# The fourth head's query thirds in the first cross-attention: three DMAs a unit instead of small evacuations

## The chip, the cores and the metric

The kernel runs on one core of one Trainium2 chip. Its time is the device time of one execution in microseconds (us). Engines are named as the profile names them: PE is TensorE's matmul, PEld its weight load, DVE is VectorE, ACT is ScalarE, POOL is GpSimd, and SPq is the DMA queue that SyncE (SP) issues.

## The reference, cut to what matters

Six blocks run one after the other, each adding to a residual `x` of 32 × 64 tokens by 512: a cross-attention, a self-attention, a feed-forward block, a second cross-attention, a second self-attention and a quantised last layer. The change is in the first one:

```python
def _L0_xattn_ref(latents, context, Wq, Wk, Wv, Wo):   # latents: layernorm(x)
    H, KV, HD = (16, 4, 96)                            # 4 query heads share a key/value head
    hidden = jnp.concatenate([context, latents], axis=1)   # 128 + 64 keys for each of 32 batches
    q = (latents @ Wq.T); k = (hidden @ Wk.T); v = (hidden @ Wv.T)
    ...
    scores = jnp.einsum('bkgqd,bksd->bkgqs', q, k) * scale
    attn = jax.nn.softmax(scores.astype(jnp.float32), axis=-1)
    out = jnp.einsum('bkgqs,bksd->bkgqd', attn, v)
    return out.reshape(...) @ Wo.T
```

## The kernel before

Every engine has its own instruction stream, and semaphores join them. A product in near-fp32 precision is made of three bf16 passes (`PASSES`): each operand is kept as a high part (`HI`, written by ScalarE as a bf16 copy) and a low part (`LO`, the rest, written by VectorE as source minus high).

**Units and slots.** The first cross-attention (`X0`, `Cross` with `packed` true) loops over 4 key/value heads (`h`) and 8 groups of 4 batches (`g`, `GB = 4`): 32 units `U`. One unit has six projection fills (`c.fills`: `q 0`, `q 1`, `kl`, `kc`, `vc`, `vl`), then four batches `n`, each with `scores`, `exp`, `norm`, `top` and `pv`, and two output products `out`. The order is written out by hand in `cross_slot`: a unit is four slots `u` = 0 to 3, and work of the next units is put ahead of time. `q 0` and `q 1` of a unit are computed in slots 2 and 3 two units earlier in its numbering (`c.early`), and its first scores (`n` = 0) stand in slot 1 of the unit before, behind the fill `vc`. All engines walk the same list of slots; each takes the steps that concern it, in that order.

**The packed query.** Four heads of 96 columns are 384 = 3 × 128. Three fills of 128 output rows hold one head each in rows 0 to 95, and one third (32 rows) of the fourth head in rows 96 to 127. Fill `q 0` makes two of them in one PSUM bank, `q 1` the last one. The scores want all four heads in rows 0 to 95 of the query buffer `q`, so `packed_io` gives, beside the large piece (96 rows), one small piece of 32 rows for each third, which is written across to rows 32i to 32i+31 of head 3. ScalarE writes the high parts on line 1097 and VectorE the low parts on line 1298: five pieces each a unit, three of them small.

**SyncE's list.** In slot `u` SP issues `cin` (line 857: a quarter of the context for the unit three ahead), in slot 0 also `xin` (line 868: two DMAs, the latents for the unit two ahead), then `top` (line 877: the DMA transpose of one batch's probabilities; it waits on line 873 for GpSimd's `plo_ok`, written on line 990, and on line 876 for `pv_full` of the batch two before), then weight loads. Row steps of the layernorms (lines 833 and 837) are appended to slots of the first and the last head.

**TensorE.** A fill waits for `proj_free`, which VectorE gives when it has evacuated the bank two fills before. The first scores of a unit wait for `proj_free` of the fills `q` and `k`, and for `exp_ok`.

Of the kernel before, what the change touches and what calls it, by code (L numbers as in the profile page):

```python
# [17 lines left out]
ALU = mybir.AluOpType  # L18
# [3 lines left out]
P = 128  # L22
# [4 lines left out]
GB = 4  # L27
# [5 lines left out]
HI, LO = 0, 1  # L33
# [97 lines left out]
def build(nc, a, out, layers=6):  # L131
    ctx = ExitStack()
    with ctx:
# [3 lines left out]
        def sem(name):  # L137
            return ctx.enter_context(nc.semaphore(name))
# [162 lines left out]
        sm = {n: sem(n) for n in names}  # L301
        w_in = [sem("w_in0"), sem("w_in1")]
        xg_in = [sem("xg_in0"), sem("xg_in1")]
        pt_in = [sem("pt_in0"), sem("pt_in1")]
        ctx_in = [[sem(f"ctx_in{par}{k}") for k in range(KC)] for par in range(2)]
        xt_in = [sem(f"xt_in{n}") for n in range(XT)]
# [98 lines left out]
        def q_view(c, par, part):  # L405
            return xb[c].q[0:c.hd, par, part, :].rearrange("p (b h t) -> p b h t", b=GB, h=c.nh)
# [32 lines left out]
        def packed_io(c, m, par, part):  # L439

            n = 1 if m else 2
            ps = proj_ps[m % 2][:, 0:n * GB * L].rearrange("p (h b t) -> p h b t", h=n, b=GB)
            q = q_view(c, par, part)
            io = [(ps[0:c.hd], q[:, :, 2 * m:2 * m + n, :].rearrange("p b h t -> p h b t"))]
            for j in range(n):
                i = 2 * m + j
                io.append((ps[c.hd:P, j], q[32 * i:32 * i + 32, :, 3, :]))
            return io

        def latent_io(c, ps, par, part, b, j):  # L450

# [3 lines left out]
        def cross_slot(c, g, u, last, first=False):  # L455

            order = []

            def put(what, n, ahead=0):
                if what in ("scores", "exp", "norm", "top", "pv"):  # L460
                    ahead, n = divmod(n, GB)
                if not (last and g + ahead >= NG or first and g + ahead < 0):
                    order.append((what, n, g + ahead))
            if g < NG or not last:
                put("cin", u, 3)
                if u == 0:
                    put("xin", 0, 2)
                put("pv", u - c.lag)
                for n, ahead in c.early[u]:
                    put("fill", n, ahead)  # L470
                put("ctx", u, 2)
                put("top", u + 2)
                put("scores", u + 3)
                for n, ahead in c.late[u]:
                    put("fill", n, ahead)
                put("exp", u + 3)
            elif u == 0:
                put("pv", -c.lag)
            if u == c.lag:
                put("out", 1, -1)  # L480
            if u == 2 + c.lag:
                put("out", 0)
            put("norm", u + 3)
            if not last:
                order += [("load", n, NG) for n in c.loads.get((g, u), ())]
                order += [("w", n, NG) for n in c.splits.get((g, u), ())]
            if (g, u) == (0, 1 + c.lag):
                order += [("w", n, 0) for n in c.out_w]
            return order
# [53 lines left out]
        def rows(what, t, s):  # L543
            return (None, what, t, s, 0, 0, 0)

        def each(c, what, U=0, ns=range(KC)):

            return [(c, what, n, U, U % 2, 0, U % NG) for n in ns]

        def opening():  # L550

            first = each(X0, "load", 0, [0, 1]) + each(X0, "cin", 0) + [rows("rest", 0, 0), rows("bz", 0, 0)]
            first += [rows("r1", 0, 0), rows("r1", 1, 0)] + each(X0, "w", 0, [0]) + [rows(k, t, 0) for k in ("r2", "ra", "rp") for t in (0, 1)]
            first += each(X0, "load", 0, [2]) + [rows("r3", 0, 0), rows("r3", 1, 0), rows("r4", 0, 0), rows("r4", 1, 0)]
            first += each(X0, "xin", 0, [0]) + each(X0, "w", 0, [1]) + each(X0, "load", 0, [3]) + each(X0, "ctx", 0) + each(X0, "w", 0, [2])
            first += [rows("r1", 2, 0), rows("r1", 3, 0)] + each(X0, "fill", 0, [0]) + [rows(k, t, 0) for k in ("r2", "ra", "rp") for t in (2, 3)] + each(X0, "fill", 0, [1])
            first += [rows("r3", 2, 0), rows("r3", 3, 0), rows("r4", 2, 0), rows("r4", 3, 0)] + each(X0, "xin", 1, [0]) + each(X0, "cin", 1) + each(X0, "cin", 2)
            first += each(X0, "fill", 0, range(2, X0.nf)) + [rows(k, t, 0) for k, _ in ROWS for t in (4, 5)] + each(X0, "ctx", 1)
            slots = [first] + cross_rest(X0) + cross_head(X0, 0, False, True)
            for t in range(6, NT):  # L560
                for k, later in ROWS:
                    slots[2 * t - 12 + later].append(rows(k, t, 0))
            return slots
# [201 lines left out]
        def _(sp):  # L765
# [83 lines left out]
            def cross(t0, c):  # L849
                def step(what, n, U, par, h, g):  # L850
                    late = not (isinstance(U, int) and U < 2)
                    if what == "cin":
                        if late:
                            sp.wait_ge(sm["ctx_ok"], t0["ctx_ok"] + (U - 1) * KC)
                        elif c is X1:
                            sp.wait_ge(sm["o_full"], T0[F0]["o_full"])
                        sp.dma_start(xb[c].cstage[:, par, n, :], a["ctxT"].rearrange("(k p) t -> p k t", p=P)[:, n, g * (GB * S):(g + 1) * (GB * S)]
                                     ).then_inc(ctx_in[par][n], 16)
                    elif what == "xin":

                        if late:
                            sp.wait_ge(sm["proj_full"], t0["proj_full"] + (U - 1) * c.nf)
                        elif c is X1:
                            sp.wait_ge(sm["proj_full"], t0["proj_full"] - (1 - U) * F0.nf)
                        if isinstance(U, int) and U < NG:
                            rows_ready(c, U)
                        for t in range(GT):
                            sp.dma_start(xg[:, par, t].rearrange("p s k t -> p (s k t)"),
                                         rows_of(c)[g * GT + t].rearrange("p s k t -> p (s k t)")).then_inc(xg_in[par], 16)
                    elif what == "top":  # L870

                        sp.wait_ge(sm["plo_ok"], t0["plo_ok"] + U * GB + (n + 1))
                        sp.sem_inc(sm["pt_go"], 1)
                        if not (isinstance(U, int) and U == 0 and n < 2):
                            sp.wait_ge(sm["pv_full"], t0["pv_full"] + U * GB + (n - 1))
                        sp.sem_inc(sm["pt_go"], 1)
                        sp.dma_start(xb[c].xpT[:, n % 2].rearrange("p j s t -> p (j s) t"),
                                     xb[c].xpb[:, n % 2].rearrange("p j m -> p (j m)"), transpose=True).then_inc(pt_in[n % 2], 16)
                    elif what == "load":
                        chunk_in(c, n, h)  # L880
                return step
# [178 lines left out]
        def _(act):  # L1060
# [8 lines left out]
            def cross(t0, c):  # L1069
                def step(what, n, U, par, h, g):  # L1070
# [12 lines left out]
                    elif what == "fill":  # L1083
# [7 lines left out]
                        if kind == "vl":  # L1091
                            for b, j in halves():
                                src, dst = latent_io(c, proj_ps[n % 2], par, HI, b, j)
                                e = act.activation(dst, src, ACT.Copy)
                        elif kind == "q" and c.packed:
                            for src, dst in packed_io(c, m, par, HI):
                                e = act.activation(dst, src, ACT.Copy)  # L1097
                        else:
                            src, dst = fill_io(c, c.fills[n], par, HI)(proj_ps[n % 2])
                            e = act.activation(dst, src, ACT.Copy, scale=c.scale if kind in ("kc", "kl") else 1.0)  # L1100
# [151 lines left out]
        def _(dve):  # L1252
# [33 lines left out]
            def cross(t0, c):  # L1286
                def step(what, n, U, par, h, g):
                    if what == "w":
                        w_split_lo(dve, c, n, h)
                    elif what == "fill":  # L1290
# [3 lines left out]
                                src, hi = latent_io(c, proj_ps[n % 2], par, HI, b, j)  # L1294
                                e = dve.tensor_tensor(latent_io(c, proj_ps[n % 2], par, LO, b, j)[1], src, hi, ALU.subtract)
                        elif c.fills[n][0] == "q" and c.packed:
                            for (src, hi), (_, lo) in zip(packed_io(c, c.fills[n][1], par, HI), packed_io(c, c.fills[n][1], par, LO)):
                                e = dve.tensor_tensor(lo, src, hi, ALU.subtract)  # L1298
                        else:
                            src, lo = fill_io(c, c.fills[n], par, LO)(proj_ps[n % 2])  # L1300
                            _, hi = fill_io(c, c.fills[n], par, HI)(proj_ps[n % 2])
# [228 lines left out]
        def _(pe):  # L1530
# [11 lines left out]
            def cross(t0, c):  # L1542
# [19 lines left out]
                def step(what, n, U, par, h, g):  # L1562
# [43 lines left out]
                    elif what == "scores":  # L1606

                        if n == 0:
                            pe.wait_ge(sm["proj_free"], 2 + t0["proj_full"] + U * c.nf + c.nqk)
                        if not (isinstance(U, int) and U == 0 and n < 2):  # L1610
                            pe.wait_ge(sm["exp_ok"], t0["exp_ok"] + U * GB + (n - 1))
                        for j in range(c.pairs):
# [279 lines left out]
```

## Time and profile before

| | |
|---|---|
| time, median of 3 runs | 2962.51 us (2961.4 to 2962.9) |
| time of the profiled execution | 2968.21 us |
| its span | 2966.3 us, 77437 instructions |
| PE, PEld busy | 88%, 61% |
| DVE, ACT, POOL busy | 55%, 51%, 52% |
| mean granted TensorE clock | 0.943 |

The span is the time from the first to the last instruction of the profiled execution. A busy share is over the whole span, so it averages the six blocks. The first cross-attention takes roughly the first 750 us.

### The profile page before, as it was taken

Reading aid. Unit: us, or ns where it says so; the run is one execution under the profiler, and the core shown is the slowest. Engines: PE = TensorE matmul, PEld = TensorE weight load, DVE = VectorE, ACT = ScalarE, POOL = GpSimd, SP = SyncE. Lnnn points to the kernel's source line nnn. Section 1 sums busy time; section 2 is a strip of 40 time slices with the busy share of each in tenths; the row PEclk is TensorE's granted clock in tenths of the full one; section 3 lists DMA queues with packets and bytes.
Section 4 is the critical chain, followed back from the end, with each engine's and each line's share of the span. In section 5 each row is a group of like instructions: output and inputs, shape, how many; then the busy total and the mean of one; then the engine's idle time right before and its main releaser. Section 6 shows DMA issues by size and latency. Waiting matters only on the chain.

```text
span 2966.3 us, 77437 instructions
## 1 busy us (share of the span) xinstructions
PE 2597.7 (88%) x31602; PEld 1815.5 (61%) x31602; DVE 1641.1 (55%) x2980; ACT 1513.6 (51%) x3754; POOL 1540.9 (52%) x1468
## 2 busy tenths in 40 slices
PE   4899989988788889998999999999999999866665
PEld 3676767766555556666776677667766676534432
DVE  3655555566678856664334433443333444668887
ACT  3666666666454433325555555555554554534345
POOL 4665555666455546554444444444444555455553
PEclk9999999999899989999999999999999999977877
DMA  6775556667456552334444444343444455433332
GB/s 190 154 157 126 129 118 127 134 154 137 114 110 125 117 120 65 93 83 92 101 101 104 93 86 115 77 106 83 115 86 115 88 110 117 95 79 84 63 64 72
DMA packets 628900, 318.76 MB, mean 107 GB/s; under 512 B 537412, under 2 KB 545476, under 8 KB 628552
## 3 DMA queue, kind: packets, MB, share of 16 engines
q1 hardware_dynamic: 628552, 313.82, 46.9%
q8 instruction: 256, 4.19, 0.6%
q14 instruction: 92, 0.75, 0.1%
HBM read 158.54 MB, written 25.17 MB: 62 GB/s over the span
## 4 chain that ended last, share of the span: by engine, by line
PE 60%; DVE 20%; ACT 7%; issue 6%; DMA 3%; POOL 2%; SPq 1%; ACTq 0%; DVEq 0%
PE bank L1538 54%; PE bank L1635 4%; DVE arena L1390 2%; DVE arena L1385 2%; DVE arena L1395 2%; DMA xg<-xn_scratch 2%; DVE arena L399 2%; DVE arena L1298 2%; ACT arena L1108 1%; ACT arena L1097 1%; DVE arena L1368 1%; ACT arena L383 1%; DVE arena L1378 1%; DVE arena L1309 1%; PE bank L1630 1%
## 5 line engine op out<-in xcount | busy, mean ns | idle before, releaser
L1538 PE MATMUL bank<-arena 128*128 128x512 bf16 (+5 forms) x9216 | 1265.9, 294 | 54.6 <-DVE arena L399 33.3
L1538 PEld LDWEIGHTS bank<-arena 128*128 128x128 bf16 (+2 forms) x9216 | 737.1, 100 | 501.9 <-issue 66.5
L1538 PE MATMUL bank<-xg,arena 128*128 128x256 bf16 (+1 forms) x7200 | 892.1, 283 | 97.6 <-DMA xg<-xn_scratch 50.3
L1538 PEld LDWEIGHTS bank<-xg,arena 128*128 128x128 bf16 (+1 forms) x7200 | 721.6, 103 | 228.0 <-issue 62.2
L983 POOL TENSOR_TENSOR arena<-arena 128x384 f32<-128x384 f32 (+1 forms) x256 | 309.0, 1207 | 516.2 <-DVE arena L1313 515.9
L978 POOL TENSOR_TENSOR arena<-arena 128x512 bf16<-128x512 f32 x256 | 301.9, 1181 | 370.4 <-ACT arena L1082 368.4
L1100 ACT ACTIVATE arena<-bank 128x512 bf16<-128x512 f32 (+2 forms) x320 | 173.8, 544 | 398.8 <-PE bank L1538 397.9
L1108 ACT ACTIVATE arena<-bank,arena 128x192 f32<-128x192 f32 x768 | 313.8, 420 | 98.9 <-DVE arena L1309 95.9
L1305 DVE TENSOR_TENSOR arena<-bank,arena 128x512 bf16<-128x512 f32 (+1 forms) x192 | 127.9, 666 | 273.9 <-ACT arena L1100 273.9
L1121 ACT ACTIVATE arena<-bank 128x192 bf16<-128x192 f32 (+1 forms) x256 | 119.2, 466 | 232.5 <-PE bank L1635 216.3
L1323 DVE TENSOR_TENSOR X<-bank,X 128x512 f32<-128x512 f32 x128 | 88.1, 689 | 267.2 <-PE bank L1538 266.2
L990 POOL TENSOR_TENSOR arena<-arena 128x256 bf16<-128x256 f32 (+1 forms) x256 | 234.5, 916 | 0.0
L1014 POOL TENSOR_TENSOR arena<-arena 128x1024 f32<-128x1024 f32 x64 | 127.5, 1993 | 169.3 <-DVE arena L1397 169.3
L1309 DVE TENSOR_REDUCE arena<-bank 128x2 f32<-128x384 f32 (+1 forms) x256 | 191.7, 749 | 2.0
L1117 ACT ACTIVATE arena<-arena 128x384 bf16<-128x384 f32 (+1 forms) x256 | 172.7, 675 | 25.8 <-POOL arena L983 18.1
L1318 DVE TENSOR_TENSOR arena<-bank,arena 128x192 bf16<-128x192 f32 (+1 forms) x256 | 133.0, 520 | 65.9 <-ACT arena L1121 62.8
L1018 POOL TENSOR_TENSOR arena<-arena 128x1024 bf16<-128x1024 f32 x64 | 137.3, 2146 | 60.2 <-ACT arena L1179 60.2
L1635 PE MATMUL bank<-arena 128*128 128x512 bf16 x640 | 161.2, 383 | 7.3 <-DMA arena<-arena 6.4
L1538 PE MATMUL bank<-arena,xg 128*128 128x128 bf16 (+3 forms) x2112 | 155.6, 229 | 5.9 <-DVE arena L1419 4.3
L1173 ACT ACTIVATE arena<-arena 128x1024 f32<-128x1024 f32 x64 | 67.6, 1056 | 180.6 <-DVE arena L1390 180.6
L1082 ACT ACTIVATE arena<-arena 128x512 bf16<-128x512 f32 x256 | 158.7, 624 | 1.5
L1108 ACT ACTIVATION_READ_ACCUMULATOR arena<-bank,arena 128x1 f32 x768 | 156.5, 204 | 0.0
(136 smaller groups left out, 2879.4 us busy)
## 6 DMA issues: line engine op xcount, KB each, us to landing
arena<-in_ctxT SPq DMA_DIRECT2D x256, 256.0 KB, 3.7
xg<-xn_scratch SPq DMA_DIRECT2D x176, 256.0 KB, 3.7
xn_scratch<-arena SPq DMA_DIRECT2D x80, 256.0 KB, 3.2
wstage<-in_L_xattn_Wq SPq DMA_DIRECT2D x8, 1024.0 KB
wstage<-in_L_xattn_Wo SPq DMA_DIRECT2D x8, 1024.0 KB
arena<-arena SPq DMA_TRANSPOSE x320, 3.7
X<-in_x SPq DMA_DIRECT2D x4, 1024.0 KB, 10.5
out_x<-X SPq DMA_DIRECT2D x16, 256.0 KB, 2.0
```

What stands on the lines that cost most here:

```text
L978: pool.tensor_tensor(xb[c].cT[:, par, LO, n, :], xb[c].cstage[:, par, n, :], xb[c].cT[:, par, HI, n, :], ALU.subtract).then_inc(sm["ctx_ok ...
L983: pool.tensor_tensor(probs[:, n % 2], probs[:, n % 2], rinv[:, n % 2, 0:c.pairs].unsqueeze(2).to_broadcast([P, c.pairs, KEYS]), ALU.mult). ...
L990: pool.tensor_tensor(both[:, :, KEYS + L:2 * KEYS], p32[:, :, 0:S], both[:, :, 0:S], ALU.subtract).then_inc(sm["plo_ok"], 1)
L1018: pool.tensor_tensor(pb[:, n % 2, LO], sc[:, n % 2].rearrange("p g k -> p (g k)"), pb[:, n % 2, HI], ALU.subtract).then_inc(sm["plo_ok"], 1)
L1082: act.activation(xb[c].cT[:, par, HI, n, :], xb[c].cstage[:, par, n, :], ACT.Copy).then_inc(sm["ctx_hi"], 1)
L1100: e = act.activation(dst, src, ACT.Copy, scale=c.scale if kind in ("kc", "kl") else 1.0)
L1108: e = act.activation(xb[c].probs[:, n % 2, j, :], score_view(c, n)[:, j // 2, j % 2, :], ACT.Exp, bias=negmax[:, n % 2, j:j + 1], scale=1. ...
L1117: act.activation(xb[c].xpb[:, n % 2, :, 0:KEYS], xb[c].probs[:, n % 2], ACT.Copy).then_inc(sm["top_ok"], 1)
L1309: dve.tensor_reduce(negmax[:, n % 2, 0:c.pairs].rearrange("p (s j) -> p s j", j=2), score_view(c, n), AX.X, ALU.max, negate=True).then_inc ...
L1318: dve.tensor_tensor(at[LO], pv_ps[:, 0:c.outs * L].rearrange("p (h t) -> p h t", h=c.outs), at[HI], ALU.subtract).then_inc(sm["pv_free"], 1)
L1538: mm = pe.matmul(ps, stat(s), mov(m), start=first and n == 0, stop=last and n == 2, skip_group_check=True)
L1635: mm = pe.matmul(pv_ps[0:hd, 0:m], stat, turned[:, :, chunk, :], start=i == 0, stop=i == 4, skip_group_check=True)
```

## The change

`packed_io` now gives a single piece of 128 rows a fill, so that ScalarE and VectorE evacuate each query fill with one instruction each, which also puts the three thirds of the fourth head into rows 96 to 127 of heads 0 to 2's columns. A new step `fourth` on SP copies them from there to rows 32i to 32i+31 of head 3, with three DMAs a unit, each for both parts (32 partitions × 8 rows of 64 bf16, 128 bytes a row, 32 KB). It waits for `proj_free` of `q 1`. The first scores of the unit wait for the DMAs' semaphore `q4_in`. The step stands in slot 0, behind `xin` and ahead of `top`, for the unit whose first scores are in slot 1.

```diff
@@ packed_io
-            q = q_view(c, par, part)
-            io = [(ps[0:c.hd], q[:, :, 2 * m:2 * m + n, :].rearrange("p b h t -> p h b t"))]
-            for j in range(n):
-                i = 2 * m + j
-                io.append((ps[c.hd:P, j], q[32 * i:32 * i + 32, :, 3, :]))
-            return io
+            q = xb[c].q[:, par, part, :].rearrange("p (b h t) -> p b h t", b=GB, h=c.nh)
+            return ps, q[:, :, 2 * m:2 * m + n, :].rearrange("p b h t -> p h b t")
@@ cross_slot
                 put("ctx", u, 2)
+                if u == 0 and c.packed:
+                    put("fourth", 0, 1)
                 put("top", u + 2)
@@ opening
-            first += each(X0, "fill", 0, range(2, X0.nf)) + ...
+            first += each(X0, "fourth", 0, [0]) + each(X0, "fill", 0, range(2, X0.nf)) + ...
@@ sync
+                    elif what == "fourth":
+                        sp.wait_ge(sm["proj_free"], 2 + t0["proj_full"] + U * c.nf + 2)
+                        q = xb[c].q[:, par, :, :].rearrange("p s (b h t) -> p (s b) h t", b=GB, h=c.nh)
+                        for i in range(3):
+                            sp.dma_start(q[32 * i:32 * i + 32, :, 3, :], q[c.hd:P, :, i, :]).then_inc(q4_in[par], 16)
@@ scalar, and likewise vector
-                            for src, dst in packed_io(c, m, par, HI):
-                                e = act.activation(dst, src, ACT.Copy)
+                            src, dst = packed_io(c, m, par, HI)
+                            e = act.activation(dst, src, ACT.Copy)
@@ tensor, scores
                         if n == 0:
                             pe.wait_ge(sm["proj_free"], 2 + t0["proj_full"] + U * c.nf + c.nqk)
+                            if c.packed:
+                                pe.wait_ge(q4_in[par], (U - par) * 24 + 48)
```

SP's list in slot 0 and the start of slot 1 of a unit in the middle heads, before (line 857 is `cin`, 868 `xin`, 877 `top`):

```order
L857 DMA arena<-in_ctxT 128x512 [waits ctx_ok]
L862 ISA
L868 DMA xg<-xn_scratch 128x1024 [waits proj_full]
L868 DMA xg<-xn_scratch 128x1024
L872 REGISTER_ALU
L877 DMA_TRANSPOSE arena<-arena 128x6x128 [waits plo_ok,pv_full]
L857 DMA arena<-in_ctxT 128x512 [waits ctx_ok]
```

The same place after (lines 856, 867 and 882 are those three steps, 874 is `fourth`):

```order
L856 DMA arena<-in_ctxT 128x512 [waits ctx_ok]
L861 ISA
L867 DMA xg<-xn_scratch 128x1024 [waits proj_full]
L867 DMA xg<-xn_scratch 128x1024
L871 REGISTER_ALU
L874 DMA arena<-arena 32x8x64 [waits proj_free]
L874 DMA arena<-arena 32x8x64 x2
L877 REGISTER_ALU
L882 DMA_TRANSPOSE arena<-arena 128x6x128 [waits plo_ok,pv_full]
L856 DMA arena<-in_ctxT 128x512 [waits ctx_ok]
```

Three DMAs have come in behind `xin` and ahead of the transpose.

TensorE's list in slot 1, where the first scores of the next unit stand between `vc` (128x96) and `vl`, before:

```order
L1538 MATMUL bank<-arena 128x96 x47
L1538 MATMUL bank<-arena 128x192 [waits exp_ok,proj_free]
L1538 MATMUL bank<-arena 128x192 x5
L1538 MATMUL bank<-arena,xg 128x96 [waits proj_free]
L1538 MATMUL bank<-arena,xg 128x96 x23
```

and after:

```order
L1544 MATMUL bank<-arena 128x96 x47
L1544 MATMUL bank<-arena 128x192 [waits exp_ok,q4_in1,proj_free]
L1544 MATMUL bank<-arena 128x192 x5
L1544 MATMUL bank<-arena,xg 128x96 [waits proj_free]
L1544 MATMUL bank<-arena,xg 128x96 x23
```

Nothing has moved there; the scores have one more semaphore to wait for.

## Rows read from the trace of the kernel before

**Rows 1.** The page's parts 1 and 2: busy time, and 40 slices.
```profile
PE 2597.7 (88%) x31602; PEld 1815.5 (61%) x31602; DVE 1641.1 (55%) x2980; ACT 1513.6 (51%) x3754; POOL 1540.9 (52%) x1468
...
PEclk9999999999899989999999999999999999977877
```

**Rows 2.** Busy time in two consecutive undisturbed units (windows view).
```profile
300.00:340.00 40.00, 39.05 (x707) 29.39 (x699) 21.27 (x52) 26.49 (x81) 23.83 (x32) 1.00 0.67 144
```

**Rows 3.** PE in order of time: start, duration, line, tile, [idle before <- releaser].
```profile
322.78 1.51 PE L1538 MATMUL bank<-xg,arena 128*96 128x256 bf16 x12 [0.18 <-DVE arena L1298]
...
326.17 0.62 PE L1630 MATMUL bank<-arena 128*32 128x128 bf16 x45
327.08 3.29 PE L1538 MATMUL bank<-arena 128*96 128x512 bf16 x18 [0.29 <-DVE arena L1303]
...
330.85 2.71 PE L1538 MATMUL bank<-arena 128*128 128x96 bf16 x54
333.40 1.19 PE L1538 MATMUL bank<-arena,xg 128*128 128x96 bf16 x24
```

**Rows 4.** SP's queue in order of time, same unit; last, `xin` of the unit before.
```profile
328.21 1.23 SPq L877 DMA_TRANSPOSE arena<-arena  x1
329.59 0.47 SPq L857 DMA_DIRECT2D arena<-in_ctxT  x1
330.18 0.83 SPq L868 DMA_DIRECT2D xg<-xn_scratch  x2
333.45 1.23 SPq L877 DMA_TRANSPOSE arena<-arena  x1
...
309.96 1.99 SPq L868 DMA_DIRECT2D xg<-xn_scratch  x2
```

**Rows 5.** Groups by line and form, 20 to 780 us: the small pieces.
```profile
L1298 DVE TENSOR_TENSOR arena<-bank,arena 32x256 bf16<-32x256 f32 x96 | 40.9, 427 | 1.3
L1097 ACT ACTIVATE arena<-bank 32x256 bf16<-32x256 f32 x96 | 36.3, 378 | 1.1
```

**Rows 6.** DMA: part 3's hardware queue; issues with KB each and median us to landing.
```profile
q1 hardware_dynamic: 628552, 313.82, 46.9%
...
xg<-xn_scratch SPq DMA_DIRECT2D x176, 256.0 KB, 3.7
...
wstage<-in_L_attn_Wo SPq DMA_DIRECT2D x32, 64.0 KB, 2.8
```

**Rows 7.** One line's own answer: issue ns min/median/max, bias rows in 4-byte elements.
```profile
L817 SPq DMA_DIRECT2D wstage<-in_L_attn_bqk x4: 692/983/1133, 684.5 to 709.2; - x4
```

**Rows 8.** First head, in order of time: PE's `vc` and scores, and SP's `xin`.
```profile
141.67 2.71 PE L1538 MATMUL bank<-arena 128*128 128x96 bf16 x54
...
143.30 1.90 SPq L868 DMA_DIRECT2D xg<-xn_scratch  x2
```

**Rows 9.** Last head, in order of time: SP's `xin`, PE's slots 1 and 2.
```profile
640.50 1.69 SPq L868 DMA_DIRECT2D xg<-xn_scratch  x2
...
638.03 2.13 PE L1538 MATMUL bank<-arena 128*128 128x96 bf16 x46
...
645.58 2.78 PE L1538 MATMUL bank<-xg,arena 128*128 128x256 bf16 x24 [1.32 <-DMA xg<-xn_scratch]
...
673.65 5.12 PE L1538 MATMUL bank<-xg,arena 128*128 128x256 bf16 x24 [3.62 <-DMA xg<-xn_scratch]
```

**Rows 10.** Opening, in order of time: eight context DMAs, unit 0's first scores, their maximum.
```profile
50.44 4.05 SPq L857 DMA_DIRECT2D arena<-in_ctxT  x8
50.54 0.66 PE L1538 MATMUL bank<-arena 96*128 96x192 bf16 x6
...
58.22 0.56 DVE L1309 TENSOR_REDUCE arena<-bank 128x2 f32<-128x384 f32 x1
```

**Rows 11.** SP's waits, 205 to 610 us: total us, times, longest.
```profile
SPq L873 <- POOL arena L990: 178.5, 74, 5.6
SPq L876 <- PE bank L1630: 18.1, 18, 2.3
```

**Rows 12.** Windows view, 8 us in the last head: ..., granted clock, DMA share, GB/s.
```profile
672.00:680.00 8.00, 6.35 (x78) 4.63 (x79) 5.47 (x10) 4.12 (x9) 4.40 (x3) 0.60 1.05 195
```

More of the change, by code:

```diff
@@ L303, in build @@
         xg_in = [sem("xg_in0"), sem("xg_in1")]
+        q4_in = [sem("q4_in0"), sem("q4_in1")]
         pt_in = [sem("pt_in0"), sem("pt_in1")]
@@ L557, in opening @@
             first += [rows("r3", 2, 0), rows("r3", 3, 0), rows("r4", 2, 0), rows("r4", 3, 0)] + each(X0, "xin", 1, [0]) + each(X0, "cin", 1) + each(X0, "cin", 2)
-            first += each(X0, "fill", 0, range(2, X0.nf)) + [rows(k, t, 0) for k, _ in ROWS for t in (4, 5)] + each(X0, "ctx", 1)
+            first += each(X0, "fourth", 0, [0]) + each(X0, "fill", 0, range(2, X0.nf)) + [rows(k, t, 0) for k, _ in ROWS for t in (4, 5)] + each(X0, "ctx", 1)
             slots = [first] + cross_rest(X0) + cross_head(X0, 0, False, True)
@@ L1296, in step @@
                         elif c.fills[n][0] == "q" and c.packed:
-                            for (src, hi), (_, lo) in zip(packed_io(c, c.fills[n][1], par, HI), packed_io(c, c.fills[n][1], par, LO)):
-                                e = dve.tensor_tensor(lo, src, hi, ALU.subtract)
+                            src, hi = packed_io(c, c.fills[n][1], par, HI)
+                            _, lo = packed_io(c, c.fills[n][1], par, LO)
+                            e = dve.tensor_tensor(lo, src, hi, ALU.subtract)
                         else:
```

## The prediction

> **What bounds the kernel now.** I read the page's busy shares first: PE leads at 88%, the evacuating engines are near half [rows 1]. A share over six blocks says nothing of one stage, so I asked for windows in the first cross-attention. In two consecutive undisturbed units PE is busy 39.05 of 40 us, ACT 26.5, DVE 21.3, at full granted clock [rows 2]. So this stage is PE's: what ACT and DVE lose or save counts only where PE waits for them. The view in order of time shows where that is. In a unit of about 20.2 us PE has two gaps: 0.18 us ahead of the fill `kl`, released by line 1298, one of the changed lines, and 0.29 us ahead of `kc` (line 1303, behind the same work on DVE) [rows 3]. The same view of SP's queue tells when DMAs can start, and this change adds a DMA that PE must wait for, so SP's place in time against PE's is the second thing to read.
>
> **What is removed.** Three small pieces on ACT (378 ns) and three on DVE (427 ns) a unit, 96 of each in all, 36.3 and 40.9 us busy [rows 5]. The large pieces keep their free size and grow from 96 to 128 rows; I take their price as unchanged. None of the 77 us lies on PE's path beyond the two gaps. If both close, that is 0.47 us a unit, about 13 us over the 29 units that are not at an edge. There is a second effect, off the path today: behind `q 0` ACT's two small pieces and then DVE's two come in a row, 2 × 0.378 + 2 × 0.427 = 1.61 us, and the maximum, exp, norm and top of slot 2's scores queue behind them. They end in GpSimd's line 990, for which SP waits ahead of slot 3's transpose (74 times, 178.5 us) [rows 11]. So SP gets to that transpose up to 1.6 us earlier. It has a second condition, the product `pv` of slot 0: 326.17 + 0.62 = 326.79 on PE, while the transpose started at 328.21 [rows 3, 4]. With 0.05 for the step, SP gains at most 328.21 − 326.84 = 1.37 us.
>
> **What is added on SP.** Three issues a unit, behind `xin`. The trace has no such DMA. Lower bound of an issue: 0.83 us for the pair of `xin`, 0.42 each [rows 4]; upper: 0.98 us for the bias rows, which are also cut into small elements [rows 7]. Pieces of 128 bytes are nearer to rows of 2 KB than to 4-byte elements, so I take 0.47: the third issue starts about 0.95 us after `xin` ends. Landing: 2.8 us for 64 KB, 3.7 for `xin`'s 256 KB [rows 6]. These 32 KB are small but stand in the queue right behind three DMAs of 256 KB, so I take 3.7. Wire time fits inside: all packets take on average 0.469 × 16 × 2966.3 / 628552 = 35 ns, and 768 packets on 16 engines are 48 each, 1.7 us. Together the fourth head is there 4.65 us after the end of `xin` (bounds: 0.84 + 2.8 = 3.6; 1.96 + 3.7 + 1.7 = 7.4, if the whole wire time came behind the landing time).
>
> The Trainium skill, on the page "DMA: Bandwidth & Descriptors", section "Rules for kernel authors", says to issue a DMA early and wait on its semaphore late, so that its fixed cost overlaps with compute. By that rule the price would be nothing if the issue stood a slot earlier; here the rows above leave less than the landing time between issue and wait, so the rule speaks against this placing.
>
> **When PE needs it.** The row that starts at 330.85 is 48 matmuls of `vc` and then the 6 first scores; `vl` follows at 333.40 [rows 3]. Six scores take about 0.5 us, so they start at about 330.85 + 2.07 = 332.9. `xin` ended at 330.18 + 0.83 = 331.0 [rows 4]; 331.0 + 4.65 = 335.65. The data would be 2.7 us late. One unit earlier the pair of `xin` took 1.99 us [rows 4], ended at 311.95, and the scores started at 312.7: 3.9 us late. Of the 19 ordinary units 6 look like that one and 13 like the other; the mean is (13 × 2.7 + 6 × 3.9) / 19 = 3.1 us.
>
> **The sum.** Lateness L is against the times of before. SP comes 1.37 us earlier; the `kl` gap lies ahead of the `pv` on which SP waits, so closing it moves both, while closing the `kc` gap brings only PE forward by 0.29. PE's net loss a unit is (L − 1.37 + 0.29) − 0.47 = L − 1.55. PE's delay does not let SP catch up, since SP's own waits hang on PE's `pv` and on the softmax behind PE's scores.
> - Ordinary units, 19: 3.1 − 1.55 = 1.55, sum 29 us.
> - First head, 5 units: SP also stores and waits for the layernorm rows. `xin` ends at 143.30 + 1.90 = 145.2, scores start at 141.67 + 2.07 = 143.7 [rows 8]; 145.2 + 4.65 − 143.7 = 6.1. 5 × 4.5 = 22 us.
> - Last head, 5 units: `xin` ends at 642.2, scores start at 640.1, L = 6.7 [rows 9]; 5.15 net. There PE already waits for `xin` itself in slot 2, 1.32 and 3.62 us in two of them [rows 9]; a PE held for the fourth head finds these landed, so I take off 2.2 each. 5 × 2.95 = 15 us.
> - Opening: the new step stands behind eight context DMAs (50.44 to 54.5), while unit 0's first scores ran at 50.54 [rows 10]. Landing at 54.5 + 4.65 = 59.2 or, with 2 MB ahead of it in the queue, about 61.5 is 11 us late for PE; but DVE took these scores' maximum only at 58.22, and would now at about 61.5 + 0.66 + 0.5 = 62.7, so the loss is about 4.5 us.
> - Two units where PE is held by something else: −1 us.
>
> That is 29 + 22 + 15 + 4.5 − 1 = about 70 us. **The clock** comes on top: after 3.62 us of idle PE's 24 matmuls took 5.12 us against 2.78, and the window shows a granted clock of 0.60, a mean over 1.2 and 2.4 GHz [rows 9, 12]. After 1.32 us of idle they took 2.78. Stalls of 4.9 us in the first head should cost some 2.4 each, 12 us; the longer ordinary ones some 5; the last head mostly has its slow stretches already. Sum: +87 us. Against the profiled execution (2968.2 us, its span 2966.3) this is 3055; that execution lies 5.7 us above the median of the runs, so in their terms I say 3050, +2.9%.
>
> **The rivals.**
> 1. *Hidden after all.* The three DMAs land before PE reaches the scores, and only the two gaps are left to gain: 13 us less, 2950, faster. For it speaks that DMAs of 32 KB are small; it needs issue and landing together to be under 4.65 − (2.7 − 1.08) = 3.0 us from the end of `xin`, and nothing in the rows is as quick with the issues counted (3.6). The first head would still be late.
> 2. *The earlier softmax does not help.* If GpSimd's line 990 is late for another reason (its own low parts of the context ahead of it), SP gains nothing: 1.37 × 29 = 40 us more, and with stalls near 3 us the clock falls in ordinary units too, 19 × 1.5 = 28 us. That is 3050 + 68, about 3118.
> 3. *Slow small packets.* The same page gives 512 bytes as the least transfer at full rate, with a read-modify-write below; its section "Why small descriptors are slow (HBM only)" exempts copies within SBUF. As a mechanism here: if each of the 48 packets an engine took twice 35 ns, landing would be 1.7 us later, 29 × 1.7 = 49 us more, 3100; the window of the queue would be fuller as well, and slot 0's transpose later.
> 4. *No change.* Lateness just under the gaps closed, 2957 to 2968.
>
> **How the numbers follow.** Chances: forecast 0.57, rival 2 0.12, rival 3 0.15, rival 1 0.09, rival 4 0.05; 0.02 is for something else, slower. The low bound of issue and landing (3.6) takes 1.05 × 29 = 30 us off the sum and most of the clock's share: about 3005. The upper one adds 2.75 × 29 = 80: 3130; rivals 2 and 3 lie at 3118 and 3100. Range 2990 to 3125; it leaves out rivals 1 and 4 and a little of the top. A difference under 0.2% (6 us) is about what a measurement of this kernel cannot tell from none. Faster 0.09, same 0.04, slower 0.87.
>
> **What the profile after would show.** ACT and DVE with 96 instructions fewer each; no gap of PE ahead of `kl` and `kc`; a new gap behind the 48 matmuls of `vc`, released by a DMA into the arena, 1.5 to 3 us in ordinary units and 4 to 5 in the first head; SP's slot 3 transpose within 0.1 us of `pv`'s end; more slow-clock stretches in the first head; everything behind the first cross-attention unchanged. I would be wrong if the new DMAs land within 3 us of the end of `xin`, if PE reaches the scores later than read here, or if single issues cost near 1 us.

## The result

The changed kernel takes 3069.78 us (median of 4 runs, 3067.09 to 3072.78) against 2962.7 us before (4 runs beside it, 2961.4 to 2963.17). The ratio is 1.0362, 95% interval 1.0344 to 1.038: 107 us slower, where 87 were forecast. The profiled execution took 3069.7 us with a span of 3067.6, which is 101 us above the span of before, because the profiled execution of before was 5.7 us slower than the median of its runs; sums of trace rows below go by these 101 us.

The page after, its parts 1 and 2, against [rows 1]:

```profile
PE 2607.1 (85%) x31384; PEld 1842.2 (60%) x31602; DVE 1597.0 (52%) x2884; ACT 1473.8 (48%) x3658; POOL 1543.0 (50%) x1468
...
PEclk9989999998989999999999999999999999977776
```

ACT has 40 us less to do and DVE 44, 96 instructions fewer each, as said. PE's work is the same (the 218 matmuls that the count lacks are records missing from the trace; the weight loads, PEld, are all there) and its share has fallen from 88% to 85%: it waits more, and its clock dips in three slices of the first third instead of one. The mean granted clock is 0.926, against 0.943 before.

Where PE waits, 20 to 860 us (waits view: total us, times, longest):

```profile
PE bank L1544 <- issue: 89.7, 45, 12.2
PE bank L1544 <- DMA arena<-arena: 40.3, 10, 13.6
```

Both are the new wait, the first for the most part. The scores wait for two or three semaphores at once, and where the view finds no landing that fits it writes "issue". The timeline has 81 of the 89.7 us, and all of the 40.3, ahead of first scores; the rest of "issue" is one wait of 2.86 us ahead of `vc` and gaps of about 0.2 us where the record of a matmul is missing. One ordinary unit of PE after, in order of time, against [rows 3]:

```profile
345.11 0.62 PE L1638 MATMUL bank<-arena 128*32 128x128 bf16 x45
345.67 3.28 PE L1544 MATMUL bank<-arena 128*96 128x512 bf16 x18
348.88 0.62 PE L1638 MATMUL bank<-arena 128*32 128x128 bf16 x45
349.43 2.21 PE L1544 MATMUL bank<-arena 128*128 128x96 bf16 x48
353.45 0.67 PE L1544 MATMUL bank<-arena 96*128 96x192 bf16 x6 [1.80 <-DMA arena<-arena]
353.95 1.19 PE L1544 MATMUL bank<-arena,xg 128*128 128x96 bf16 x24
```

The row of 54 matmuls is cut in two: 48 of `vc`, then 1.80 us of nothing, then the 6 first scores. The gap ahead of `kc` is gone (0.56 us from the start of `pv` to that of `kc`, 0.91 before). SP's queue in the same unit, against [rows 4]:

```profile
345.86 1.23 SPq L882 DMA_TRANSPOSE arena<-arena  x1
347.24 0.46 SPq L856 DMA_DIRECT2D arena<-in_ctxT  x1
347.84 2.06 SPq L867 DMA_DIRECT2D xg<-xn_scratch  x2
350.02 1.95 SPq L874 DMA_DIRECT2D arena<-arena  x3
352.25 1.24 SPq L882 DMA_TRANSPOSE arena<-arena  x1
```

The transpose starts 0.13 us behind the end of `pv` (345.11 + 0.62 = 345.73), where it was 1.42 behind. The three new issues start 4.3 us behind `pv`, and PE goes on 3.4 us after their start. The new line's own answer:

```profile
L874 SPq DMA_DIRECT2D arena<-arena x96: 595/612/1533, 52.8 to 840.7; - x96
...
DMA to landing us min/median/max: 1.9/3.2/8.0
```

### The profile page after: what moved, and what is told of

It is laid out like the page before. It is cut to its first block, busy times and chain, and to the rows that moved or that the text cites. A ratio compares the mean times of both kernels' runs of the same rounds, so it can differ in the third digit from the quotient of the medians.

```text
span 3067.6 us, 77150 instructions
## 1 busy us (share of the span) xinstructions
PE 2607.1 (85%) x31384; PEld 1842.2 (60%) x31602; DVE 1597.0 (52%) x2884; ACT 1473.8 (48%) x3658; POOL 1543.0 (50%) x1468
## 4 chain that ended last, share of the span: by engine, by line
PE 63%; DVE 18%; issue 7%; ACT 6%; DMA 3%; POOL 2%; SPq 2%; ACTq 0%; DVEq 0%
PE bank L1544 56%; PE bank L1643 4%; DVE arena L1396 2%; DVE arena L1391 2%; DMA arena<-arena 2%; PE bank L1638 2%; DVE arena L1401 2%; DVE arena L400 2%; DVE arena L1374 1%; ACT arena L384 1%; DVE arena L1384 1%; ACT arena L1113 1%; ACT arena L1178 1%; DVE stats L1279 1%; DVE xn L1288 1%
## 5 line engine op out<-in xcount | busy, mean ns | idle before, releaser
L1544 PE MATMUL bank<-arena 128*128 128x512 bf16 (+5 forms) x9015 | 1252.2, 294 | 181.6 <-issue 92.1
L1544 PEld LDWEIGHTS bank<-arena 128*128 128x128 bf16 (+2 forms) x9216 | 746.0, 101 | 624.6 <-issue 186.9
L1544 PE MATMUL bank<-xg,arena 128*128 128x256 bf16 (+1 forms) x7200 | 880.3, 281 | 64.7 <-DMA xg<-xn_scratch 30.8
L1544 PE MATMUL bank<-arena,xg 128*128 128x128 bf16 (+3 forms) x2097 | 174.4, 248 | 7.8 <-DVE arena L1425 4.3
L1300 DVE TENSOR_TENSOR arena<-bank,arena 64x192 bf16<-64x192 f32 (+1 forms) x256 | 99.5, 389 | 129.4 <-ACT arena L1099 126.6
L1099 ACT ACTIVATE arena<-bank 64x192 bf16<-64x192 f32 (+1 forms) x256 | 90.1, 352 | 152.7 <-PE bank L1544 150.4
```

Of the source, the lines that this page charges most:

```text
L1544: mm = pe.matmul(ps, stat(s), mov(m), start=first and n == 0, stop=last and n == 2, skip_group_check=True)
```

## The experiments

Ratios are against the kernel before, run beside each on the same chip; its median was 2961.4 us for the first four and 2961.0 for the last four, against 2962.7 beside the changed kernel. Where a start of `vl` is named, it is that of the 24 matmuls of `vl` behind the first scores.

**1. The step one slot earlier.** `fourth` is issued in slot 3, ahead of `top`, for the unit two ahead, right after `q 1` is evacuated (unit 1's stands in the opening's rest).

```diff
-                if u == 0 and c.packed:
-                    put("fourth", 0, 1)
+                if u == 3 and c.packed:
+                    put("fourth", 0, 2)
                 put("top", u + 2)
...
+            if c.packed:
+                a += put(("fourth", 0, 1))
             d = put(("scores", 2, 0), ...)
```

> The changed kernel with the step `fourth` put ahead of `top` in slot 3, as soon as `q 1` is evacuated and one slot before where it stood. Theory A (the price is the place: issued behind `xin` the data comes after PE wants it): the DMAs land some 5 us before the first scores, PE's wait behind `vc` is gone from every unit, and what is left is the gain from the two closed gaps: 2962.7 - 13 = 2950, between 2940 and 2960. Rival B (the price is the three DMAs themselves, their traffic and SP's time): the issue takes as long anywhere, so most of the loss stays, 3030 or more.

Measured: 2941.99 us (2940.28 to 2947.39), ratio 0.9935 (0.9921 to 0.995). The same three DMAs with the same 32 KB each now make the kernel 20 us faster than before, not 107 slower. SP and PE of ordinary units in order of time:

```profile
339.04 1.95 SPq L876 DMA_DIRECT2D arena<-arena  x3
341.26 1.24 SPq L884 DMA_TRANSPOSE arena<-arena  x1
342.66 0.46 SPq L858 DMA_DIRECT2D arena<-in_ctxT  x1
343.61 0.80 SPq L869 DMA_DIRECT2D xg<-xn_scratch  x2
```

```profile
323.62 0.62 PE L1640 MATMUL bank<-arena 128*32 128x128 bf16 x45
324.17 2.71 PE L1546 MATMUL bank<-arena 128*128 128x96 bf16 x54
326.72 1.19 PE L1546 MATMUL bank<-arena,xg 128*128 128x96 bf16 x24
...
343.61 2.63 PE L1546 MATMUL bank<-arena 128*128 128x96 bf16 x53
```

Issuing takes 1.95 us here too; it just costs nothing in an ordinary unit. The `vc` and score rows are whole again, and a unit is 343.61 − 324.17 = 19.44 us, less than the 20.2 of before. Theory A holds and B falls.

**2. In slot 0, ahead of `cin` and `xin`.**

```diff
+                if u == 0 and c.packed:
+                    put("fourth", 0, 1)
                 put("cin", u, 3)
...
                 put("ctx", u, 2)
-                if u == 0 and c.packed:
-                    put("fourth", 0, 1)
```

> The changed kernel with `fourth` still in slot 0 but ahead of `cin` and `xin` instead of behind them. Theory A: issued about 1.5 us earlier, so the ordinary wait of 2.3 us shrinks to 0.8 and most slow-clock stretches behind it go; but `xin` starts 2 us later, which PE feels in the first and last head: 3069.8 - 29 x 1.5 - 20 = about 3005, between 2985 and 3030. Rival B: no difference beyond 10 us, 3060 to 3080.

Measured: 2963.81 us (2956.48 to 2971.14), ratio 1.0005 (0.9994 to 1.0016). The direction is A's, the size is not: 106 us came back, not 65. SP's queue shows why:

```profile
329.09 1.23 SPq L882 DMA_TRANSPOSE arena<-arena  x1
330.46 1.97 SPq L874 DMA_DIRECT2D arena<-arena  x3
332.57 0.50 SPq L856 DMA_DIRECT2D arena<-in_ctxT  x1
333.20 1.70 SPq L867 DMA_DIRECT2D xg<-xn_scratch  x2
```

`pv` ended at 328.96 in that unit, so the issues start 1.5 us behind it instead of 4.3: `cin`, `xin` and the steps between took 2.8 us in the unit shown above, not the 1.5 I had put in. Most ordinary units no longer wait for the fourth head. But `xin` now stands behind the new step, and between 205 and 610 us PE waits for it eight times, up to 1.4 us. By the starts of `vl`, this kernel is 4 us behind the first one at the end of the first head, 14 at the start of the last head and 25 at unit 31, so the middle heads and the last head each cost some 11 us.

**3. The wider evacuations alone.** The step is left out after unit 1, and PE waits only in units 0 and 1. The fourth head of the later units computes with the queries of those two, so the result is not the kernel's; the work of each instruction is the same.

```diff
-                if u == 0 and c.packed:
-                    put("fourth", 0, 1)
...
+            if c.packed:
+                a += put(("fourth", 0, 1))
...
-                            if c.packed:
+                            if c.packed and isinstance(U, int) and U < 2:
                                 pe.wait_ge(q4_in[par], (U - par) * 24 + 48)
```

> The wider evacuations alone: the DMAs and PE's wait for them are kept only for units 0 and 1, so the fourth head of all later units computes with the queries of those two (this part of the computation is left out; the work per instruction is the same). Theory A: 2950, the same as with the step in slot 3 within 5 us. Rival B: 2950 as well, but then the kernel with the step in slot 3 lies 80 us above it. If narrow pieces are not on the path at all: 2963.

Measured: 2930.48 us (2924.96 to 2938.34), ratio 0.9894 (0.9877 to 0.9912), 31 us faster than before, where 13 were expected by both theories. In order of time, and last the row ahead of `kl` in the kernel before:

```profile
449.55 0.66 PE L1544 MATMUL bank<-arena 96*128 96x192 bf16 x6
450.04 1.48 PE L1544 MATMUL bank<-xg,arena 128*96 128x256 bf16 x12
...
453.39 0.62 PE L1638 MATMUL bank<-arena 128*32 128x128 bf16 x45
453.97 1.27 PE L1544 MATMUL bank<-arena 128*96 128x512 bf16 x5
...
321.94 0.66 PE L1538 MATMUL bank<-arena 96*128 96x192 bf16 x6
```

From the start of `pv` to that of `kc` it is 0.58 us, against 327.08 − 326.17 = 0.91 [rows 3]: 0.33 lost, where the bracket said 0.29. For `kl` the starts say 450.04 − 449.55 = 0.49 against 322.78 − 321.94 = 0.84, 0.35 lost, where the bracket said 0.18. So the two gaps were worth 0.68 us a unit, not 0.47, about 20 us over 29 units. A further part is at the four places where PE waits for VectorE's split of the next head's weights: 12.9 us in four waits before, 7.2 here. The rest was not pinned down. The kernel is 11.5 us below experiment 1, where at most 5 were expected, and that is what the DMAs still cost there. By the starts of `vl` 10 us of it come in the first head, between units 3 and 7: there PE waits for `xin` four times in experiment 1, 6.4 us in all between 100 and 205 us, and once, 0.8 us, here. The opening's wait for the fourth head is in both (12.9 us here).

**4. The DMAs alone.** The kernel before, with three DMAs of the same shape at the place of the change, from a constant into rows 96 to 127; nobody waits for them.

```diff
+                    elif what == "fourth":
+                        sp.wait_ge(sm["proj_free"], 2 + t0["proj_full"] + U * c.nf + 2)
...
+                        src = identb[0:32, 0:L].unsqueeze(1).to_broadcast([32, 2 * GB, L])
+                        for i in range(3):
+                            sp.dma_start(q[c.hd:P, :, i, :], src).then_inc(q4_in[par], 16)
```

> The kernel before, with its small evacuations, and three DMAs of the same shape (32 partitions x 8 x 128 bytes, from a constant into rows that nobody reads) at the place where the change has them; nobody waits for them. It prices SP's time and the DMA traffic alone. Theory A: SP is some 2 us later for slot 0's transpose, which has slack in ordinary units; a little in the last head, where SP is busy: +0 to +12, 2963 to 2975. Rival B: +60 or more, 3020 and up.

Measured: 2966.82 us (2957.77 to 2976.99), ratio 1.0019 (1.0006 to 1.0033). SP's 2 us a unit and the traffic cost 5 us over the whole kernel (2 to 10 by the interval); 102 of the 107 us are the waiting and what follows from it, net of the gain from the evacuations. B falls a second time.

**5. The evacuations in the old pieces, the DMAs kept.**

```diff
-            return ps, q[:, :, 2 * m:2 * m + n, :].rearrange("p b h t -> p h b t")
+            io = [(ps[0:c.hd], q[0:c.hd, :, 2 * m:2 * m + n, :].rearrange("p b h t -> p h b t"))]
+            for j in range(n):
+                io.append((ps[c.hd:P, j], q[c.hd:P, :, 2 * m + j, :]))
+            return io
...
```

> The changed kernel, DMAs and all, with the evacuations cut into the old number of pieces again (96 rows, and 32 rows for each third, now straight into rows 96 to 127). It undoes the half of the change that helps. Theory A (the shorter evacuations bring SP's transposes forward by up to 1.4 us and close two gaps of PE): both are lost, 1.8 to 2.1 us in each of some 29 units, 3069.8 + 53 to 60 = about 3125, between 3100 and 3140. Rival C (SP gains nothing from the shorter evacuations): only the two gaps come back, 0.7 x 29 = 20, 3090 or less.

Measured: 3126.19 us (3122.75 to 3129.41), ratio 1.0556 (1.0536 to 1.0576), 56 us above the changed kernel. PE's `pv`, SP's transpose behind it, and PE's two waits, in order of time:

```profile
337.60 0.62 PE L1640 MATMUL bank<-arena 128*32 128x128 bf16 x45
...
339.64 1.23 SPq L885 DMA_TRANSPOSE arena<-arena  x1
...
348.10 1.12 PE L1546 MATMUL bank<-arena 96*128 96x192 bf16 x6 [3.60 <-issue]
...
364.72 3.29 PE L1546 MATMUL bank<-arena 128*96 128x512 bf16 x18 [0.29 <-DVE arena L1311]
```

The transpose starts 339.64 − (337.60 + 0.62) = 1.42 us behind the end of `pv`, as before the change. The wait is 3.60 us in this unit, and the `kc` gap of 0.29 is back. In the mean of twelve units of the middle heads the wait is 3.45 us, against 2.3 in the same twelve of the changed kernel. This is A's number, and rival 2 of the prediction falls with C: the shorter evacuations do bring SP forward, and hide part of the price of the DMAs that came with them.

**6. More work for PE.** 36 matmuls of a constant into a free PSUM bank stand ahead of each unit's first scores from unit 1 on; all else is the changed kernel.

```diff
                         if n == 0:
+                            if c.packed and not (isinstance(U, int) and U == 0):
+                                for _ in range(36):
+                                    pe.matmul(bank[3][:, 0:P], identb[:, :], identb[:, :], start=True, stop=True, skip_group_check=True)
```

> The changed kernel with 36 more matmuls of 128 columns (a constant, into a PSUM bank that this stage leaves free) ahead of each unit's first scores from unit 1 on, about 2 us of work in the place of a wait of 2.3 us in ordinary units and 3.7 in the first head. They leave the wait's end where it is. Theory D (about 1.5 us a unit of the loss is TensorE running at 1.2 GHz behind the wait): the clock stays up in ordinary units, so the kernel with MORE matmuls is faster, 3069.8 - 20 to 45 = 3025 to 3050, granted clock of the stretch 0.98 or more against 0.94. Rival E (the clock costs nothing there, since the fourth head's DMAs set the pace): no change or slower, 3065 to 3085.

Measured: 3043.61 us (3041.02 to 3045.57), ratio 1.0275 (1.0256 to 1.0294). With 1116 matmuls more the kernel is 26 us faster than the changed one. The windows view of the same two stretches, of the changed kernel and then of this one (busy time of PE, PEld, DVE, ACT, POOL, then granted clock, DMA share, GB/s):

```profile
320.00:440.00 120.00, 107.76 (x1824) 81.17 (x1833) 51.63 (x124) 64.49 (x196) 63.32 (x85) 0.94 0.54 121
500.00:620.00 120.00, 106.20 (x1792) 80.67 (x1804) 49.66 (x118) 62.38 (x189) 61.18 (x83) 0.93 0.51 117
```

```profile
320.00:440.00 120.00, 114.16 (x2040) 89.08 (x2037) 51.78 (x125) 66.07 (x201) 64.07 (x86) 1.00 0.57 127
500.00:620.00 120.00, 116.48 (x2129) 90.59 (x2128) 53.18 (x128) 67.05 (x205) 65.21 (x88) 1.00 0.57 131
```

The granted clock rises from 0.94 and 0.93 to 1.00. The rows behind a wait show the same. In the changed kernel, first scores, `vl`, a fill of 512 columns and the next `pv`:

```profile
330.41 0.66 PE L1544 MATMUL bank<-arena 96*128 96x192 bf16 x6 [1.89 <-DVE arena L1311]
330.90 1.94 PE L1544 MATMUL bank<-arena,xg 128*128 128x96 bf16 x24
333.06 2.61 PE L1544 MATMUL bank<-arena 128*128 128x512 bf16 x8 [0.22 <-issue]
335.60 0.62 PE L1638 MATMUL bank<-arena 128*32 128x128 bf16 x45
```

and with the 36 matmuls ahead:

```profile
412.64 0.66 PE L1544 MATMUL bank<-arena 96*128 96x192 bf16 x6 [0.41 <-issue]
413.13 1.19 PE L1544 MATMUL bank<-arena,xg 128*128 128x96 bf16 x24
414.15 2.11 PE L1544 MATMUL bank<-arena 128*128 128x512 bf16 x9
416.19 0.62 PE L1641 MATMUL bank<-arena 128*32 128x128 bf16 x45
```

From the start of `vl` to the start of `pv` it is 4.70 us in the first and 3.06 in the second. In the five units 18 to 22 of the changed kernel it is 4.70, 4.72, 3.06, 4.56 and 4.70 us, 1.3 more in the mean than the 3.06 of experiment 1 and of this kernel. Theory D holds in the middle heads, where the lead over the changed kernel grows from 1 us at unit 6 to 20 at unit 24: a wait of about 2 us costs itself, and then some 1.2 GHz time behind it. In units 3 to 6, in the first head, rival E is nearer. The rows behind the wait are quick there too in three units of four, but hardly anything is gained, since PE still waits 2.6 to 3.6 us for the fourth head behind the 2 us of added matmuls, where it waited 3.6 to 3.8 in all.

**7 and 8. Mending the best placing.** From experiment 1: unit 0's step goes ahead of the second `xin` and the eight context DMAs of the opening; then also the sixteen issues of the next stage's Wo are moved two slots later.

```diff
-            first += ... + each(X0, "xin", 1, [0]) + each(X0, "cin", 1) + each(X0, "cin", 2)
-            first += each(X0, "fourth", 0, [0]) + each(X0, "fill", 0, range(2, X0.nf)) + ...
+            first += ... + each(X0, "fourth", 0, [0]) + each(X0, "xin", 1, [0]) + each(X0, "cin", 1) + each(X0, "cin", 2)
+            first += each(X0, "fill", 0, range(2, X0.nf)) + ...
@@ only in the second
-                    slots[where + 1] += each(c, "load", 0, [n + 2])
+                    slots[where + (3 if c is A0 and n == 1 else 1)] += each(c, "load", 0, [n + 2])
```

> The kernel with the step in slot 3, and unit 0's step put ahead of the second `xin` and of the eight context DMAs in the opening. PE's wait of 13.2 us for unit 0's fourth head shrinks to about 4; of that some 4 us are on the path, since VectorE's row work came in between before: 2942 - 4 = 2938, between 2930 and 2943. Rival: VectorE's rows hide it all, 2942.

> The same, and in the last head the sixteen issues of the next stage's Wo (7.6 us of SP) moved two slots later, behind the unit's `fourth` and `xin`. PE's wait of 5.5 us at unit 28's first scores goes with its slow stretch, and part of those next to it: 6 to 9 us less than the kernel with the opening alone, about 2930. Rival: the Wo issues then delay a later `cin`, `xin` or transpose by as much, 2938.

Measured: 2934.2 us (2931.83 to 2940.4), ratio 0.9912 (0.9896 to 0.9928), and 2932.92 us (2923.05 to 2938.52), ratio 0.9901 (0.9882 to 0.9921). The opening's wait falls from 13.22 us to 2.93 in the first, which is 7.8 us faster than experiment 1 where 4 were expected. The two are the fastest kernels that compute everything, and the second can't be told from the first. PE's waits of some 2 us and more at first scores in the last head, in the first and then in the second:

```profile
611.66 0.66 PE L1546 MATMUL bank<-arena 96*128 96x192 bf16 x6 [2.97 <-issue]
639.49 1.12 PE L1546 MATMUL bank<-arena 96*128 96x192 bf16 x6 [5.77 <-issue]
664.95 0.66 PE L1546 MATMUL bank<-arena 96*128 96x192 bf16 x6 [2.03 <-DVE arena L1313]
```

```profile
612.31 0.66 PE L1546 MATMUL bank<-arena 96*128 96x192 bf16 x6 [3.05 <-issue]
663.64 1.11 PE L1546 MATMUL bank<-arena 96*128 96x192 bf16 x6 [4.62 <-issue]
```

The wait of 5.77 us went, and one unit later 2.03 became 4.62. By the starts of `vl` the second kernel is 5.0 us ahead in the first of these units, 0.9 in the next and level two units on (688.27 and 688.25): all of it was given back, so the expectation of 6 to 9 us was a miss and its rival came true. Where the time went in each row was not followed up; SP being short of time in that head fits it.

## Why the prediction was right, and where its sizes were off

- **The mechanism.** Issued behind `xin`, needed a slot later, late by some 2 us: experiments 1 and 2 moved nothing but the place and took away 128 and 106 us. Rival 1 is excluded by the result, rival 3 by experiment 4 and by the landing times (3.2 us in the median, where it needed 3.7 + 1.7), rival 2 by experiment 5. SP's gain of at most 1.37 us was 1.42 − 0.13 = 1.29.
- **Issue and landing.** An issue is 0.61 us (0.47 taken), a landing 3.2 in the median (3.7 taken). In the first head the fourth head's data is there 130.27 − 126.38 = 3.9 us after the end of `xin`, against 4.65 in the sum: PE's wait there is 3.82 us and not 4.9.

```profile
125.57 0.81 SPq L867 DMA_DIRECT2D xg<-xn_scratch  x2
126.42 2.41 SPq L874 DMA_DIRECT2D arena<-arena  x3
```

```profile
130.27 1.12 PE L1544 MATMUL bank<-arena 96*128 96x192 bf16 x6 [3.82 <-issue]
```

- **The ordinary units** are the term that was mis-sized. In twelve of units 10 to 23 the wait runs from 1.80 to 2.84 us, 2.3 in the mean; the sum had 3.1 − 1.37 + 0.29 = 2.0, close. (At the changes of head, units 8, 16 and 24, it is 4.19, 5.11 and 5.12 us; the sum had no term for these.) But a unit went from 20.2 us to (617.00 − 501.02) / 5 = 23.2, starts of first scores five units apart: 3.0 more, where the sum had 1.55 and 5 us for the clock over all of them. Against the 19.44 us of experiment 1, 2.3 is the wait and 1.5 is left, of which 1.3 is the slow stretch behind the wait (the rows under experiment 6). With the clock kept up by added matmuls, a unit of the same stretch takes (599.93 − 488.57) / 5 = 22.3 us, by the starts of `vl`, so 0.9 of the 1.3 came back there. I had read that 1.32 us of idle cost nothing and 3.62 a lot, and put the ordinary wait with the first; it belongs between. Over 19 units that is 57 us instead of 34.
- **The two gaps** were read from the brackets, 0.47 us; from start to start they were 0.68, so the base that the wait was added to was 0.2 us lower than I thought. Seen against before, this partly hides the size of the clock's share.
- **First and last head.** By the starts of first scores, the changed kernel was 6 us behind at unit 1, 25 at unit 7, 75 at unit 24, and 101 at the end of the span. The sum had about 9 and then 35 to 40 at the first two, so too much for the first head, and 18 for the last seven units against 26. In the first head the time from `xin` to the data was 0.75 us too long in the sum, in the unit shown, and 12 us were added for the clock. Experiment 6 gave back only 1 us there, so slow rows in that head seem to be covered by the next wait for the fourth head; this was not tested by itself. In the last head one wait is 12.20 us, behind the Wo issues; I had subtracted the waits for `xin` that it would cover, and not seen how far SP falls back. The first head's terms were too large and those of the ordinary units and the last head too small; that the total came within 20 us is in part luck.

The Trainium skill's rule on the page "DMA: Bandwidth & Descriptors", section "Rules for kernel authors", that a DMA is issued early and waited for late so that its fixed cost overlaps, is what these runs show: 3069.8 us where PE is ready for the data 1.6 us after the first issue starts (350.02 to 349.43 + 2.21), 2942.0 us in experiment 1, where it is 6.8 us.

## What to carry to other kernels

Before work is moved from an engine to a DMA, find the queue position at which it will be issued and the instruction that will wait for it, and put the landing time between them; the same evacuations with the same three DMAs of 32 KB a unit cost 107 us at one place and gained 20 at another. A wait on TensorE of about 2 us has to be priced with the slow stretch behind it, here 1.3 us behind 2.3, unless the engine only waits out the next transfer anyway, as in the first head. Measure a gap from start to start: the idle in brackets leaves out what the modelled end of the row before covers.

## What the hardware showed that I had not expected

- TensorE's granted clock reacts to regular waits of about 2 us. After the wait of 1.80 us shown in the result section the 24 matmuls of `vl` took 1.19 us, but after 1.89 us in the unit before (the rows under experiment 6) they took 1.94, and the nine of 512 columns behind them took longer too, 2.8 us against 2.1 (the record of the first of the nine is missing there). Which of the two happens varied from unit to unit; the mean over ten units was 0.94. Adding matmuls in place of the wait brought it to 1.00 and made the kernel 26 us faster.
- A wider evacuation is free: 128 rows took 597 ns on ACT and 690 on DVE, against 593 and 686 for 96 rows, all of 512 columns, so a separate piece of 32 rows of 256 columns (378 and 427 ns) is paid almost in full.
- Copies within the SBUF in pieces of 128 bytes landed in 1.9 us at the least, and 768 such pieces a unit, with SP's time for their issues, cost 5 us over the whole kernel when nobody waited for them (experiment 4).
